# A decoder layer: weighted values of two groups together, a third buffer of probabilities in the place of late weights

## The diff under test

Nothing of the arithmetic changes. `weigh` runs for two groups, back to back, at the end of every second step, into the two halves of bank 6; one raw copy of 512 columns and one item of four transposes follow for the pair, and `flip` now uses the whole bank. `probs` gets a third buffer, `probs_third`, in the memory of `down[:, DOWN_CUT:FC-1, :]`, so the load of those weights moves from step 22 to step 58, behind the last weighing. The tables that place items in steps are set anew; the expert stage begins at step 61 in place of 60.

```diff
-WEIGHTS_AT = (4, 13, 12, 16, 17, 22)
+WEIGHTS_AT = (4, 13, 12, 16, 17, 58)
...
-READY = (0, 8, 12, 17, 22, 38, 38, 38)
+READY = (0, 5, 12, 18, 25, 38, 39, 37)
...
-    (0, 0): (19, 42, 43, 21, (22, 22), 23, 50, 53),
+    (0, 0): (19, 42, 43, 21, (22, 23), 23, 54, 57),
...
-    (1, 1): (49, 102, 103, 51, (52, 54), 54, 112, 112, 57, 60),
-    (1, 2): (51, 109, 111, 55, (55, 56), 56, 118, 118, 60, 63),
-    (1, 3): (59, 121, 124, 62, (63, 64), 65, 134, 137, 69, 72),
+    (1, 1): (49, 102, 103, 51, (52, 54), 54, 112, 114, 58, 61),
+    (1, 2): (51, 109, 111, 55, (55, 55), 56, 118, 118, 60, 61),
+    (1, 3): (59, 120, 125, 62, (62, 64), 65, 134, 137, 69, 70),
...
-                self.add(p2 + FLIP_AT, 1, ("flip", n + i))
+                if i % 2 == 1:
+                    self.add(p2 + FLIP_AT, 1, ("flip", n + i))
...
+        probs_third = down[:, DOWN_CUT:FC - 1, :].rearrange("p c e -> p (c e)").rearrange("p (u n) -> p u n", u=3)
...
-                return bank[:, VBANK, n // 2:n]
+                return bank[:, VBANK, :]
...
+        def probs_of(n):
+            return probs_third if n % 3 == 2 else probs[:, n % 3, :, :]
...
-                    if n >= 2:
-                        act.wait_ge(s_pv, n - 1)
-                    act.activation(probs[:, n % 2, 0, :], ps[:, 3, :], ACT.Exp).then_inc(s_exp, 1)
+                    if n >= 3:
+                        act.wait_ge(s_pv, n - 2)
+                    act.activation(probs_of(n)[:, 0, :], ps[:, 3, :], ACT.Exp).then_inc(s_exp, 1)
...
-                if before is not None:
+                if before is not None and before % 2 == 1:
                     act.wait_ge(s_pv, before + 1)
...
-                    copy(o_raw[:, before % NRAW, :], ps[:, VBANK, 0:S]).then_inc(s_raw, 1)
+                    at = (before - 1) % NRAW
+                    copy(o_raw[:, at:at + 2, :].rearrange("p i s -> p (i s)"), ps[:, VBANK, :]).then_inc(s_raw, 2)
...
+                            act.wait_ge(s_pv, len(GROUPS))
                             act.dma_start(down[:, DOWN_CUT:FC - 1, :], w_down[:, DOWN_CUT:FC - 1, :])\
...
-                    n = it[1]
-                    pe.wait_ge(s_raw, n + 1)
-                    for q in range(2):
-                        last = pe.transpose(dst[:, P * q:P * q + P], o_raw[:, n % NRAW, P * q:P * q + P], ident[:, :])
+                    pe.wait_ge(s_raw, it[1] + 1)
+                    for i, n in enumerate((it[1] - 1, it[1])):
+                        for q in range(2):
+                            last = pe.transpose(dst[:, S * i + P * q:S * i + P * q + P], o_raw[:, n % NRAW, P * q:P * q + P],
+                                                ident[:, :])
...
-                if n >= 1:
-                    pe.wait_ge(s_raw, n)
-                if in_vbank["items"]:
-                    pe.wait_ge(s_item[1], in_vbank["items"])
+                if n % 2 == 0:
+                    if n >= 2:
+                        pe.wait_ge(s_raw, n)
+                    if in_vbank["items"]:
+                        pe.wait_ge(s_item[1], in_vbank["items"])
...
-                if before is not None and c < 0:
+                if before is not None and before % 2 == 1 and c < 0:
+                    weigh(before - 1)
                     weigh(before)
```

More of the change, by code:

```diff
@@ L81 @@
 HPT = (4, 2)
-WEIGHTS_AT = (4, 13, 12, 16, 17, 22)
-TURN_AT = ((1, 1), (2, 0), (4, 0))
-Q1_AT = (2, 9, 18)
-K1_AT = (5, 10, 17)
+WEIGHTS_AT = (4, 13, 12, 16, 17, 58)
+TURN_AT = ((1, 0), (2, 0), (4, 0))
+Q1_AT = (2, 8, 18)
+K1_AT = (5, 10, 16)
 V1_AT = (7, 14, 23)
 V1_FIRST_AT = (2, 1)
-K2_AT = (19, 29, 34, 42)
-V2_AT = (22, 31, 38, 43)
+K2_AT = (19, 30, 34, 42)
+V2_AT = (22, 31, 37, 43)
 PAD_AT = {
-    (0, 1): (2, 8),
-    (0, 2): (10, 12),
+    (0, 1): (2, 6),
+    (0, 2): (10, 10),
     (0, 3): (18, 18),
-    (1, 0): (24, 25),
-    (1, 1): (31, 32),
-    (1, 2): (37, 40),
+    (1, 0): (24, 26),
+    (1, 1): (31, 31),
+    (1, 2): (37, 39),
     (1, 3): (41, 41),
@@ L211, in __init__ @@
                                   if ("gates", 0) in its or ("gates", 1) in its))
+        assert p2 + 1 < WEIGHTS_AT[-1] < self.moe0
         self.steps = self.moe0 + 2 * FC + DOWN_LAG
@@ L688, in _ @@
                     for u, width, count in todo:
-                        blk = probs[:, n % 2, u, :].rearrange("p (h q) -> p h q", q=width)[:, :, 0:P]
+                        blk = probs_of(n)[:, u, :].rearrange("p (h q) -> p h q", q=width)[:, :, 0:P]
                         pool.wait_ge(s_exp, count)
@@ L789, in copy_item @@
                 elif kind == "flip":
-                    n = it[1]
-                    a, b, g = GROUPS[n]
+                    a, b, _ = GROUPS[it[1]]
                     d, unit = DH[a] + 1, B * a + b
@@ L795, in copy_item @@
                         act.wait_ge(s_norm, unit - 1)
-                    heads = slice(2 * (g % RUN) + g // RUN, H1, G1) if a == 0 else slice(HG * g, HG * g + HG)
-                    last = copy(flat_of(a, b)[:, :, :, heads].rearrange("p q d j -> p q j d"),
-                                src.rearrange("p (q j r) -> p q j r", q=2, j=HG)[:, :, :, 0:d])
+                    for i, n in enumerate((it[1] - 1, it[1])):
+                        g = GROUPS[n][2]
+                        heads = slice(2 * (g % RUN) + g // RUN, H1, G1) if a == 0 else slice(HG * g, HG * g + HG)
+                        last = copy(flat_of(a, b)[:, :, :, heads].rearrange("p q d j -> p q j d"),
+                                    src[:, S * i:S * i + S].rearrange("p (q j r) -> p q j r", q=2, j=HG)[:, :, :, 0:d])
                 elif kind == "back":
@@ L837, in _ @@
                     act.wait_ge(s_p2, 2 * n + 2)
-                    act.activation(probs[:, n % 2, 1:3, :], ps[:, 4:6, :], ACT.Exp).then_inc(s_exp, 1)
+                    act.activation(probs_of(n)[:, 1:3, :], ps[:, 4:6, :], ACT.Exp).then_inc(s_exp, 1)
                 before = line.pass2.get(s - 1)
-                if before is not None:
+                if before is not None and before % 2 == 1:
                     act.wait_ge(s_pv, before + 1)
@@ L1316, in weigh @@
                 pe.wait_ge(s_keep, keeps_until(n))
-                if n >= 1:
-                    pe.wait_ge(s_raw, n)
-                if in_vbank["items"]:
-                    pe.wait_ge(s_item[1], in_vbank["items"])
+                if n % 2 == 0:
[3 more added lines that the diff above has]
+                        pe.wait_ge(s_item[1], in_vbank["items"])
                 in_vbank["weighed"] = n + 1
-                w = probs[:, n % 2, :, :]
+                w = probs_of(n)
+                out_at = S * (n % 2)
                 for kb in range(2):
@@ L1330, in weigh @@
                             src = w[:, x, S * i:S * i + S] if kb == 0 else w[:, 2, S * x + P * i:S * x + P * i + P]
-                        last = mm(ps[32 * j:32 * j + 32, VBANK, P * kb:S], v_s[a][:, 2 * b + kb, d * h:d * h + 32],
+                        last = mm(ps[32 * j:32 * j + 32, VBANK, out_at + P * kb:out_at + S], v_s[a][:, 2 * b + kb, d * h:d * h + 32],
                                   src, kb == 0, kb == 1)
@@ L1410, in _ @@
                         last.then_inc(done, 1)
-                if before is not None and c == 0:
+                if before is not None and before % 2 == 1 and c == 0:
+                    weigh(before - 1)
                     weigh(before)
```

## What the kernel has to compute

```python
def attn(xn):                       # first: H=32, G=8, D=8; second: 16 heads, D=16, keys from ctx
    scores = einsum('bagst', q, k) / sqrt(D)
    probs = softmax(where(causal, scores, -inf))
    out = einsum('bagst,bgtd->bagsd', probs, v)
    return out.reshape(b, s, e) @ Wo
def ffn(xn):
    h = silu(xn @ w_gate) * (xn @ w_up)         # 8 experts and the shared one
    return sum_e gates[e] * (h_e @ w_down_e) + shared
x = x + attn1(layernorm(x))
x = x + attn2(layernorm(x), ctx)
x = x + ffn(layernorm(x))
```

## Baseline

| what | value |
|---|---|
| median of 3 runs | 374.35 us |
| the profiled execution's own time | 379.13 us |
| its span | 377.4 us |
| TensorE busy | 350.4 us (93%) |
| VectorE busy | 234.3 us (62%) |
| ScalarE busy | 206.2 us (55%) |
| GpSimd busy | 155.5 us (41%) |
| granted TensorE clock, mean | 0.985 |
| chain that ended last | PE 70%, issue 11%, DVE 7%, ACT 6%, POOL 3% |

### Its profile

How to read it: one execution, slowest core, us unless ns; L and a number is a source line. 1 busy time by engine, 2 the same in 40 slices (tenths; PEclk the granted TensorE clock), 3 DMA queues, 4 the chain that set the end, 5 groups by cost and what they waited for, 6 DMA issues and landing times.

```text
span 377.4 us, 7008 instructions
## 1 busy us (share of the span) xinstructions
PE 350.4 (93%) x2519; PEld 258.3 (68%) x2519; DVE 234.3 (62%) x499; ACT 206.2 (55%) x408; POOL 155.5 (41%) x232
## 2 busy tenths in 40 slices
PE   7988999998999999999998979869989979999995
PEld 7654655554566556667676767658878858888885
DVE  6766556548685785665656946575875763654543
ACT  2523656755576576586434777645445745454441
POOL 4602536326247238253434344323444444445531
PEclk9998999999999999999999999999999989999999
DMA  4545063255622363905156000004211003332001
GB/s 156 160 83 118 6 83 103 80 185 73 85 92 47 42 85 54 118 6 78 28 67 85 3 7 2 3 2 140 57 56 57 0 0 92 107 88 76 8 0 56
DMA packets 12609, 24.42 MB, mean 65 GB/s; under 512 B 1664, under 2 KB 4144, under 8 KB 12576
## 3 DMA queue, kind: packets, MB, share of 16 engines
q1 hardware_dynamic: 11232, 17.73, 24.5%
q10 hardware_dynamic: 1344, 6.25, 5.2%
HBM read 13.26 MB, written 1.08 MB: 38 GB/s over the span
## 4 chain that ended last, share of the span: by engine, by line
PE 70%; issue 11%; DVE 7%; ACT 6%; POOL 3%; DMA 1%; POOLq 0%; DVEq 0%; ACTq 0%
PE ps L1149 43%; PE ps L1155 17%; PE ps L1230 3%; PE ps L1170 3%; PE ps L1337 2%; PE ps L1178 2%; POOL up_half L704 1%; DMA q_stack<-neg_T 1%; POOL down_half L714 1%; DVE neg_row L1045 1%; PE ps L1236 1%; DVE low L999 1%; DVE neg_row L1048 1%; ACT xnT L725 1%; ACT neg_T L725 1%
## 5 line engine op out<-in xcount | busy, mean ns | idle before, releaser
L691 POOL TENSOR_SCALAR_AFFINE_SELECT probs<-probs 128x512 f32<-128x512 f32 (+1 forms) x112 | 63.6, 578 | 105.7 <-ACT probs L838 83.3
L1155 PE MATMUL ps<-x_half,up_half 128*128 128x512 f32 (+1 forms) x300 | 75.6, 402 | 4.2 <-POOL up_half L704 4.2
L1149 PE MATMUL ps<-q_stack,k_heads 104*128 104x512 f32 (+2 forms) x224 | 68.1, 397 | 1.6 <-DMA q_stack<-neg_T 1.6
L1155 PEld LDWEIGHTS ps<-x_half,up_half 128*128 128x128 f32 (+1 forms) x300 | 55.8, 192 | 16.4 <-POOL up_half L704 5.0
L838 ACT ACTIVATE probs<-ps 128x1024 f32<-128x1024 f32 x48 | 49.2, 1025 | 29.9 <-PE ps L1149 29.8
L704 POOL TENSOR_TENSOR up_half<-up_s,up_half 128x512 fp32r<-128x512 f32 (+1 forms) x26 | 34.0, 1306 | 71.8 <-ACT up_half L725 71.8
L1149 PE MATMUL ps<-k_heads,q_stack 96*128 96x512 f32 (+1 forms) x160 | 60.9, 444 | 1.3 <-DVE neg_row L1045 0.8
L1045 DVE TENSOR_REDUCE neg_row<-ps 128x4 f32<-128x1024 f32 x32 | 39.2, 1224 | 31.2 <-PE ps L1149 31.2
L669 POOL TENSOR_SCALAR k_heads<-k_rep,head_mask 104x256 fp32r<-104x256 f32 (+1 forms) x48 | 33.4, 716 | 33.5 <-DVE k_rep L993 23.4
L725 ACT CAST hid_half<-shared 128x512 fp32r<-128x512 f32 (+1 forms) x26 | 16.1, 620 | 53.3 <-DVE shared L1126 48.5
L1149 PE MATMUL ps<-probs,v 128*32 128x256 f32 (+1 forms) x768 | 41.2, 331 | 2.2 <-ACT flat L725 1.9
(11 more groups left out here) (113 smaller groups left out, 486.7 us busy)
## 6 DMA issues: line engine op xcount, KB each, us to landing
q_stack<-high SPq DMA_DIRECT2D x14, 256.0 KB, 4.9
up_s<-in_w_up ACTq DMA_DIRECT2D x4, 792.0 KB, 4.2
k_rep<-high SPq DMA_DIRECT2D x8, 256.0 KB, 5.0
k_rep<-gates_rows SPq DMA_DIRECT2D x8, 256.0 KB, 3.6
q_stack<-low SPq DMA_DIRECT2D x7, 256.0 KB, 5.9
down<-in_w_down ACTq DMA_DIRECT2D x2, 768.0 KB, 4.1
res<-in_x SPq DMA_DIRECT2D x4, 256.0 KB, 4.6
k_rep<-low SPq DMA_DIRECT2D x4, 256.0 KB, 5.9
```

The source lines that it names most:

```text
L691: pool.affine_select(out=blk, in_=blk, compare_op=ALU.is_ge, fill=0.0, base=0, pattern=[[0, 512 // width], [1, P]], channel_multiplier=-1)\
L1149: return pe.matmul(dst, lhsT, rhs, start=start, stop=stop)
L1155: last = pe.matmul(dst, a, b, start=start and k == 0, stop=stop and k == len(todo) - 1, **more)
```

## Forecast, written ahead of the run

TensorE, busy 93% of the span, was taken to bound the attention steps where the change acts. The terms -2.5 - 1 - 0.5 + 0.5 + 0.5 + 0.5 gave -2.5 us, so 371.8 us, range 368 to 376.

## Timing with the edit

The kernel now needs 3.6% more time.

The changed kernel took 390.83 us (median of 3 runs, 390.54 to 392.01) against 374.35 us: ratio 1.0357, 95% interval 1.0292 to 1.0421. It is 16.5 us slower in the medians, where 2.5 us less were forecast.

A forecast was written before the change was run, and what follows sets the result against it.

The forecast's parts named there:

- The saving of the pairs: TensorE's attention weighings: changing to the four strips and back is paid once per pair, 0.14 us each, 3.4 us, counted 2.5.
- The uneven steps may cost another 0.5 us: Attention steps: the short step without a weighing leaves VectorE's maxima little slack, a cost of 0.5 us.
- The late load: Last down weights, issued two steps before the expert stage, arrive about on time; 0.5 us of cost counted.
- The waits ahead of weighings: TensorE idles 2.2 us there, mostly behind copies of flips; flips every second step, never in the weighing step, save 1 us.
- The gain of 0.5 us at the end of attention: Last few attention steps, where ScalarE is on the path: 24 wide raw copies beat 48 narrow ones, perhaps 0.5 us.
- 0.5 us of cost: End of attention: two weighings and two flips follow one another with nothing to hide them, about 0.5 us.
- The strongest rival: Strip change costs nothing, short steps wait for VectorE's 1.22 us maxima in most of 24 pairs, late load holds: 377 us.
- Its two other conditions: In the 377 us case: the strip change costs nothing, and the late load holds the expert stage for 2 us.

## Looking back

### Why the prediction was wrong

Words used below: a weighing is the product of probabilities and values of one group; the kernel before has one at the end of every step, the changed kernel two at the end of every second step. The transpose of maxima is TensorE's transpose of VectorE's negated row maxima, once per run of four groups. A time "at full clock" is the time less span × (1 − granted clock), an estimate; it is 373.0 us for the kernel before and 378.0 us for the changed one. In later batches the kernel before took 378.4 us as measured.

The main cause of the slower kernel is that TensorE now waits for VectorE where a weighing used to fill the time, and loses clock behind such waits. Weighings at every second step leave the other step 0.79 us shorter on TensorE, while VectorE still needs 1.23 us for the second maxima of every step, and more behind it. Between the first and the last transpose of maxima TensorE's idle time rose from 9.0 to 17.5 us, and the time lost to a granted clock below full from 1.7 to 8.4 us; the work saved there was about 5.3 us. With only VectorE's reductions shortened, the changed kernel took 378.12 us instead of 390.83, and the kernel before 376.41 instead of 378.4. The new placing tables, which set the steps in which projections, norms and paddings run, are the second cause: with the tables of before put back and the weighings left in pairs the kernel took 383.82 us, with a weighing at each step put back and the new tables left 385.27 us, with both put back 381.29 us.

- **The saving of the pairs came, and was larger than forecast.** The forecast was 0.14 us a pair, 3.4 us in all, counted as 2.5. A pair held TensorE for 1.44 us where two single weighings held it for 1.58; but the scores on either side of a missing weighing took 0.20 us less too, which the prediction did not count. The work saved was about 5.3 us between the first and the last transpose of maxima.
- **The failing step: "The uneven steps may cost another 0.5 us".** The mechanism was named, VectorE's maxima with little slack in the short step, and mis-sized: the idle time of attention grew by 8.5 us. Two things were not worked out. The run of four groups ends on the same parity as the steps without a weighing, so all 12 transposes of maxima stand behind such a step, and 11 of them have lost a weighing there; six waited for the maxima, 0.68 to 2.78 us each. Items behind them lose cover as well, such as a transposed output that waits 1.45 us for a part made by VectorE instead of 0.66 us. With the tables of before but weighings in pairs, idle time was still 16.05 us, against 9.0 us with single weighings, so pairing by itself brings 7.0 us of it.
- **The clock was left out of the sum.** Before, the profiled execution had the granted clock at 0.985, and a run at 0.999 took 373.8 us. The changed kernel's median run had 0.967: 12.8 us. With a weighing at each step again, and the new tables kept, the clock was back at 0.975 to 0.986 and the kernel took 385.27 us. Whether a given wait brings a fall differs between runs of one kernel, so the clock's share is known only roughly: against the 378.4 us that the kernel before took in later batches the loss would be 12.4 us, not 16.5.
- **The new tables were not priced at all.** The prediction does not mention them. They cost 1.7 us at full clock with weighings in pairs (378.0 against 376.3) and 5.4 us with single ones (378.0 against 372.6); as measured, 7.0 and 4.0 us.
- **The late load, the transfer of the last down weights behind the last weighing, counted as 0.5 us, showed no cost**: alone in the kernel before it gave a ratio of 1.004 (0.9975 to 1.0104). It is issued three steps ahead of the expert stage (58 and 61), not two as the prediction says.
- **The waits ahead of weighings did shrink**, as forecast with 1 us: the 2.2 us put down to copies of flips became 0.9 us, put down to GpSimd's mask. **The gain of 0.5 us at the end of attention did not come:** from the last transpose of maxima to the first expert product it took 35.83 us instead of 33.83, where 0.5 us of cost had been set against that gain.
- **The strongest rival**, short steps that wait for VectorE, had the right mechanism, but its 377 us was too low for the same reason: it held no clock and no tables. Its two other conditions did not hold: the change of strips was not free of cost, and no cost of the late load was seen.

What stays open is which entries of the tables cost their time, why their cost and that of the pairs do not add up at full clock, and how the 12 us of lost clock in the changed kernel divide among single waits.

### What to carry to other kernels

Where a bound engine alternates with another in a fixed order, work that looks like pure cost is also the cover for the other engine's latency. Before batching it, list what waits behind the step that loses it, with parity. Then compare the time left on the bound engine with the chain on the other: here VectorE needed 1.23 us for the reduction and 0.4 us for two short instructions behind it, against a step that became 0.79 us shorter on TensorE. Wherever TensorE's granted clock can fall, count a new wait together with the fall that may follow it, and compare variants at equal clock as well as by their times before judging a part of a change. A time at full clock is an estimate, so look at its spread over the runs before trusting a difference of 1 or 2 us.

### What the runs showed of the hardware that was not expected

A conversion of 32 elements on VectorE that otherwise takes 0.18 us took 2.28 us at 58.90. The timeline of all engines after:

```profile
55.73 3.65 POOL L675 TENSOR_SCALAR k_heads<-k_rep,head_mask 104x256 fp32r<-104x256 f32 x8
...
58.90 2.28 DVE L1072 CAST neg_pair<-neg_row 128x32 fp32r<-128x32 f32 x1
...
59.34 1.22 POOL L697 TENSOR_SCALAR_AFFINE_SELECT down<-down 128x512 f32<-128x512 f32 x2
60.51 0.63 POOL L697 TENSOR_SCALAR_AFFINE_SELECT probs<-probs 128x512 f32<-128x512 f32 x1
61.22 0.19 DVE L1073 TENSOR_TENSOR neg_pair<-neg_row,neg_pair 128x32 fp32r<-128x32 f32 x1
61.55 0.30 PE L1233 MATMUL ps<-ident,neg_pair 128*128 128x128 f32 x1 [2.78 <-DVE neg_pair L1073]
```

The conversion ends at 61.18, and GpSimd's row of instructions at 61.14. The Trainium skill, "SBUF — State Buffer", SBUF: two separate sides, says that VectorE in some modes and GpSimd share a port pair under an exclusive lock, held for a whole instruction. The overlap in this trace agrees, but the conversion waited for the end of several instructions in a row, and no run here took GpSimd's work away to show it. The new tables put eight paddings of `k_heads` into one step (10, 10) in place of 10 and 12, and the masks of two groups follow them closely. This one event made TensorE's longest wait of the trace, 2.78 us, and a fall of the clock followed. With the tables of before put back and all else as changed, the wait ahead of the same transpose was 0.68 us.

The spread of the kernel before was also not expected: 373.8 to 379.0 us, almost wholly the granted clock (0.999 to 0.985). A lower granted clock did not always cost time, though: with shorter maxima in the changed kernel, runs at 0.979 and at 0.988 both took 378.1 us.
